# Cross-attention and routed experts on one core: ranks, scatters and pads moved between their neighbours

## The chip, the cores and the metric

One core of a Trainium2 chip runs the whole program. Its engines are PE (matrix products), DVE (vector), ACT (activations), POOL (GpSimd, which also issues the indirect transfers) and SP, which issues most of the plain transfers. The metric is the device time of one execution in microseconds (us); the kernel before takes 1188.9 us, the median of 3 runs between 1187.2 and 1188.9.

## The reference, cut to what matters

The input `x` is 8 batches of 256 tokens of 512 numbers; each batch has a context of 256 rows that serves as keys and as values.

```python
q = layernorm(x) @ Wq.T
s = coef * (q @ ctx.T);  s -= max(s)
s = where(s < 54th largest of the row, -inf, s)      # keep 54 of 256
x = x + (softmax(s) @ ctx) @ Wo.T
h = layernorm(x)
p = softmax(h @ gate_w.T)                            # 16 experts
w, ids = top_k(p, 6);  w /= sum(w)
y = sum over the 6 chosen experts of  w_e * (silu(h @ g_e.T) * (h @ u_e.T)) @ w2_e.T
x = x + y + the same form once with a shared expert twice as wide (no weight)
```

All products are made to float32 accuracy from pairs of rounded parts: every operand is split into a high part (a rounding copy) and a low part (the difference), and three products are summed.

## The kernel before, in words

**Attention by batches.** Every engine has its own program order, written out by hand as a function `iteration(i)`. Step `i` of PE holds the probabilities' transposes and the attention of batch `i-1`, its output product, the scores of batch `i+1`, the transposes and queries of batch `i+2`, the router's logits of batch `i-2` and, for the batches 0 to 3, half of the shared expert on the tokens of batch `i-2`. In the same step DVE looks for the 54 largest scores of batch `i` (`first_round`, `top_round`, `masked_probs`), adds the residual of batch `i-1`, takes the statistics of its second layer norm and ends with the router of batch `i-2`, whose last signal is `sel_ready`.

**Sorting the tokens.** `ranks(b)` on PE counts, by products with a triangle of ones, how many earlier tokens chose each expert. `positions(b, part)` on DVE makes the row numbers from it, in four parts, and signals `idx_ready`. `scatter(b, t)` on POOL then issues 6 indirect transfers for each 128 tokens: 12 for a batch, each a copy of the normalized tokens to their expert's region of `sorted_dram`. In step `i` this is done for batch `i-3`.

**POOL's step.** POOL also splits the context (`split_ctx_n`, `split_ctx_t`) and takes the roots of the variances (`root1`, `root2`). `root2(i-1)` releases ACT's `ln2_apply(i-1)`. On ACT the instructions behind it are `router_exp(i-2)`, `shared_silu(i-2, 1)` and so on, in this order. The order on POOL before:

```python
if within(i): split_ctx_n(i)
...
if within(i - 1): root2(i - 1)
if within(i + 2): split_ctx_t(i + 2)
...
if within(i - 3): scatter(i - 3, 0)
if within(i + 3) and i >= 0: root1(i + 3)
...
if within(i - 3): scatter(i - 3, 1)
```

**The blocks.** After the steps come blocks of 128 rows in three groups: 8 blocks with the shared expert's first half (`gate_up(0)`, `bridge(n)`), then the routed blocks, each loaded from `sorted_dram`, then 16 blocks for the shared expert's second half. A block on PE is the transposes of the next block's tokens (`block_transpose`), the transposes of the block before it (`hidden_transpose`), `gate_up` and the `down` of the block before. The transposes of the first routed block stand in `bridge(7)` and wait for its load.

**What the first sorted load waits for.** SP fills the tail of each of the 16 regions with zeros (a pad, whose row is only known when the last batch is counted), one more block behind the last region, and loads weight set 2, all ahead of the first sorted load. That load waits until every pad and every scatter has landed. DVE computes the output's row numbers (`rows_y`, 8 wide operations) between two blocks of the bridge. POOL splits each expert's weights in two when a slot becomes free.

Of the kernel before, what the change touches and what calls it, by code (L numbers as in the profile page):

```python
# [33 lines left out]
P = 128  # L34
# [12 lines left out]
INSIDE = 4  # L47
# [9 lines left out]
OUT_BEHIND = 4  # L57
FILLS = BATCH - 1
# [14 lines left out]
LOWEST = -3.0e38  # L73
SENTINEL, TAKEN = -1.0, -2.0
# [34 lines left out]
def xattn_moe(nc, x, ctx_n, ctx_t, wq_t, wo_t, beta_q, beta_k, gate, log_tau, gate_w_t,  # L109
              w13, w2, sw13, sw2, out):  # L110
    with ExitStack() as stack:
# [171 lines left out]
        ps_rank = ps[:, 2, HPAD:HPAD + TPB * EXPERTS].rearrange("p (t e) -> p t e", e=EXPERTS)  # L283
        ps_tot = ps[:, 2, HPAD + TPB * EXPERTS:HPAD + (TPB + 1) * EXPERTS]
# [79 lines left out]
        padded = sem("padded")  # L364
        rank_mm = sem("rank_mm")
# [89 lines left out]
        def _(sp):  # L455
# [88 lines left out]
            for m in range(1, UNROLL):  # L544
                sp.dma_start(sorted_dram[bass.ds(row + m * P, P), :], zeros).then_inc(padded, 16)
            sp.wait_ge(w_ready, 1 + READY)
            sp.dma_start(raw[:, 0:W13], w13_v[:, 1, :]).then_inc(set2_in, 16)
            load_down(raw[:, W13:WSET], w2_v, 1, set2_in)
# [12 lines left out]
            sp.wait_ge(padded, 16 * (EXPERTS + UNROLL - 1))  # L561
# [3 lines left out]
            with sp.Fori(FIRST_ROUTED, FIRST_ROUTED + 1) as g:  # L565
                for j in range(UNROLL):
                    load_sorted(g * UNROLL + j, j, first=True)

# [4 lines left out]
            with sp.Fori(FIRST_ROUTED + 1, FIRST_SPARE) as g:  # L573
                load_group(g)
            used = load_used(sp)
# [18 lines left out]
        def _(pe):  # L594
# [105 lines left out]
            def shared_gate_up(b, t):  # L700
# [4 lines left out]
                else:  # L705
                    reached(pe, shid_ready, s)
                for c in range(KC):
# [36 lines left out]
            def block_transpose(n, j):  # L744
# [3 lines left out]
                if isinstance(n, int) and n == 0:  # L748
                    pe.wait_ge(shid_ready, 2 * INSIDE)
                else:  # L750
# [27 lines left out]
            def down(n, j, off):  # L778
                pe.wait_ge(ht_lo, n + 1)
                if isinstance(n, int) and n < 2:  # L780
                    pe.wait_ge(x1_ready, TILES)
                else:
# [10 lines left out]
            def ranks(b):  # L793
                reached(pe, sel_ready, b + 1)
                reached(pe, rank_taken, b)
                reached(pe, rexp_ready, b + 1)
                if inside(b + 1):
                    reached(pe, sht_lo_ready, 2 * (b + 1) + 1)
                else:
                    reached(pe, sy_added, 2 * INSIDE)  # L800
                pe.matmul(ps_rank[:, 0, :], upper[:, :], sel[:, 0, :], start=True, stop=True)
                pe.matmul(ps_rank[:, 1, :], upper[:, :], sel[:, 1, :], start=True, stop=False)
                pe.matmul(ps_rank[:, 1, :], ones[:, :], sel[:, 0, :], start=False, stop=True)
                for t in range(TPB):
                    mm = pe.matmul(ps_tot, ones[:, :], sel[:, t, :], start=t == 0, stop=t == TPB - 1)
# [33 lines left out]
            def iteration(i):  # L839
                if within(i - 1):  # L840
                    transpose_probs(i - 1)
                if within(i - 2):
# [19 lines left out]
                if within(i - 3):  # L862
                    ranks(i - 3)
# [71 lines left out]
        def _(act):  # L935
# [197 lines left out]
            tokens_hi(2, 2)  # L1133
            gate_silu(1)
            router_exp(BATCH - 1)
# [24 lines left out]
        def _(dve):  # L1160
# [134 lines left out]
            def positions(b, part):  # L1295
                if part == 0:
                    dve.wait_ge(rank_mm, b + 1)
                    if within(b + 1):
                        dve.wait_ge(lg_mm, b + 2)
                    kstep.order()  # L1300
                    kstep.did(dve.tensor_tensor(posn[:, :, :], ps_rank, posbase[:, :].unsqueeze(1).broadcast_to([P, TPB, EXPERTS]),
# [4 lines left out]
                elif part == 1:  # L1306
                    kstep.order()
                    dve.tensor_tensor(posbase[:, :], posbase[:, :], ps_tot, ALU.add).then_inc(rank_taken, 1)
# [66 lines left out]
            def iteration(i):  # L1375
                if within(i + 1):
                    queries_lo(i + 1, 1)
                if within(i - 1):
                    lo(pt[1], ps_pt, pt[0], pt_hi, i, pt_lo)
                if within(i):  # L1380
                    dve.wait_ge(sc_taken, i + 1)
                    first_round(i)
                if inside(i - 2):
# [3 lines left out]
                if within(i):  # L1387
                    top_round(i, 1)
                    top_round(i, 2)
# [30 lines left out]
                if within(i - 3):  # L1420
                    positions(i - 3, 0)
                    positions(i - 3, 1)
# [5 lines left out]
                if within(i - 3):  # L1428
                    positions(i - 3, 2)
                if within(i):  # L1430
                    masked_probs(i)
                if within(i - 3):
                    positions(i - 3, 3)
                if within(i):
# [129 lines left out]
            tokens_lo(2, 2)  # L1564
            hidden(1)
            iteration(BATCH + 1)
# [63 lines left out]
            half_t = TILES // 2  # L1630
            wide = flat_x2[:, 0:half_t * TOPK * (EXPERTS - 1)].rearrange("p (r e) -> p r e", e=EXPERTS - 1)
            shape = [P, half_t * TOPK, EXPERTS - 1]
            for half in range(2):
                part = idx[:, half * half_t:(half + 1) * half_t, :].rearrange("p t k -> p (t k)")
                rows = rows_y[:, half * half_t:(half + 1) * half_t, :].rearrange("p t k -> p (t k)")
                step.order()
# [276 lines left out]
```

## Time and profile before

| | before |
|---|---|
| runs, median of 3 | 1188.9 us |
| profiled execution, own time | 1183.1 us |
| its span | 1181.2 us |
| PE busy | 1112.7 us, 94% of the span |
| DVE busy | 562.8 us, 48% |
| ACT busy | 321.0 us, 27% |
| POOL busy | 577.5 us, 49% |
| TensorE clock granted, mean of the span | 0.975 |

The page says that PE is busy nearly all the time, so that time is lost or won where PE waits, and where its clock is low after a wait. The clock row of the page is below 9 tenths only in the slices 8, 9 and 12, that is from 207 to 266 us and from 325 to 354 us.

### The profile page before, as it was taken

The numbers are of one execution on the slowest core, as the hardware profiler recorded it, in microseconds if no ns is written. First come the engines' busy times: TensorE is split into PE (matmuls) and PEld (weight loads), VectorE is DVE, ScalarE is ACT, GpSimd is POOL, SyncE is SP. The second block draws the span as 40 slices with busy tenths as digits, with TensorE's granted clock in tenths as the row PEclk, the third lists the DMA queues.
The fourth block names the chain that finished last, engine by engine and source line by source line (L and its number), as shares of the span: only waits on it lengthen the run. The fifth ranks groups of instructions, "written<-read, shape, count | busy, mean of one in ns | idle before, by whom it ended". The sixth has DMA issues, their size and how long they took to land.

```text
span 1181.2 us, 24628 instructions
## 1 busy us (share of the span) xinstructions
PE 1112.7 (94%) x6782; PEld 1036.9 (88%) x6783; DVE 562.8 (48%) x1442; ACT 321.0 (27%) x597; POOL 577.5 (49%) x368
## 2 busy tenths in 40 slices
PE   5789999868949999999999999999999999999998
PEld 4689999758949999999999999999999999899997
DVE  4887788774633434343333434333343333343333
ACT  3455455323302222221222222122222222121221
POOL 3552455566567315342405325315489888674400
PEclk9999999869969999999999999999999999999999
DMA  8286469657774444244244243342497996987721
GB/s 303 76 321 230 154 248 390 257 205 291 268 257 132 151 155 154 82 145 159 76 154 155 81 155 132 104 146 90 146 254 199 212 230 162 201 179 162 175 89 45
DMA packets 91208, 210.36 MB, mean 178 GB/s; under 512 B 10416, under 2 KB 10416, under 8 KB 88608
## 3 DMA queue, kind: packets, MB, share of 16 engines
q0 software_dynamic: 27024, 83.57, 25.7%
q1 hardware_dynamic: 48880, 98.51, 24.6%
q10 hardware_dynamic: 15264, 27.79, 6.4%
q8 instruction: 19, 0.31, 0.1%
q14 instruction: 21, 0.17, 0.0%
HBM read 113.76 MB, written 96.08 MB: 178 GB/s over the span
## 4 chain that ended last, share of the span: by engine, by line
PE 69%; POOL 2%; DMA 2%; issue 1%; DVE 0%; SPq 0%; ACT 0%; DVEq 0%; ACTq 0%; POOLq 0%
PE ps L765 39%; PE ps L788 21%; PE ps L753 5%; PE ps L775 3%; POOL sorted_dram L1727 2%; DMA sorted_dram<-xn_all,idx 1%; DMA acc<-y_dram,rows_y 0%; DMA y_dram<-arena 0%; DMA arena<-sorted_dram 0%; DVE tail L1167 0%; DVE acc L1479 0%; DVE arena L1485 0%; ACT tail L939 0%; SPq L550 0%; ACTq L1033 0%
## 5 line engine op out<-in xcount | busy, mean ns | idle before, releaser
L765 PE MATMUL ps<-slots,tail 128*128 (+1 forms) x3120 | 533.9, 326 | 0.0
L765 PEld LDWEIGHTS ps<-slots,tail 128*128 128x128 f32 x3120 | 499.9, 189 | 0.0
L788 PE MATMUL ps<-slots,tail 128*128 (+1 forms) x1170 | 290.5, 393 | 6.1 <-DVE tail L1167 6.1
L788 PEld LDWEIGHTS ps<-slots,tail 128*128 128x128 f32 x1170 | 216.8, 189 | 44.5 <-DVE tail L1167 6.8
L939 ACT ACTIVATE tail<-ps 128x512 fp32r<-128x512 f32 (+2 forms) x276 | 140.7, 558 | 298.2 <-PE ps L753 277.7
L1801 POOL CAST slots<-raw 128x4352 fp32r<-128x4352 f32 x16 | 62.9, 3934 | 307.1 <-PE ps L788 292.3
L1167 DVE TENSOR_TENSOR tail<-ps,tail 128x512 fp32r<-128x512 f32 (+2 forms) x276 | 165.6, 639 | 61.8 <-ACT tail L939 61.5
L1473 DVE SCALAR_TENSOR_TENSOR arena<-arena,weight,ps 128x352 f32<-128x352 f32 x106 | 61.5, 580 | 269.1 <-ACT arena L1029 269.1
L1845 POOL DMA_INDIRECT acc<-y_dram,rows_y x96 | 148.8, 1550 | 54.1 <-issue 30.6
L1029 ACT ACTIVATE arena<-ps 128x352 f32<-128x352 f32 x130 | 60.3, 464 | 412.6 <-PE ps L765 412.6
L1803 POOL TENSOR_TENSOR slots<-raw,slots 128x4352 fp32r<-128x4352 f32 x16 | 153.5, 9592 | 1.4
L1485 DVE COPY arena<-ps 128x512 f32<-128x512 f32 x106 | 73.3, 691 | 104.9 <-PE ps L788 104.9
L1727 POOL DMA_INDIRECT sorted_dram<-xn_all,idx x72 | 73.8, 1025 | 44.9 <-issue 26.8
L753 PEld LDWEIGHTS ps<-ident,arena 128*128 128x128 f32 x520 | 63.5, 139 | 33.5 <-DMA arena<-sorted_dram 11.7
L753 PE MATMUL ps<-ident,arena 128*128 128x128 f32 x520 | 78.6, 274 | 14.2 <-DMA arena<-sorted_dram 10.9
L775 PE MATMUL ps<-ident,arena 128*128 128x128 f32 x390 | 64.2, 274 | 0.3 <-DVE arena L1470 0.3
L635 PE MATMUL ps<-slots 128*128 128x256 f32 x384 | 51.8, 296 | 8.2 <-DVE slots L1167 8.2
L635 PEld LDWEIGHTS ps<-slots 128*128 128x128 f32 x384 | 50.2, 204 | 9.6 <-DVE slots L1167 6.3
L673 PE MATMUL ps<-slots,tail 128*128 128x512 f32 x192 | 48.5, 411 | 9.2 <-DVE tail L1167 6.8
L673 PEld LDWEIGHTS ps<-slots,tail 128*128 128x128 f32 x192 | 37.9, 200 | 17.9 <-DVE tail L1167 7.4
L775 PEld LDWEIGHTS ps<-ident,arena 128*128 128x128 f32 x390 | 47.0, 142 | 0.8 <-DVE arena L1470 0.5
L1470 DVE TENSOR_TENSOR arena<-arena,ps 128x352 f32<-128x352 f32 x24 | 12.5, 521 | 55.7 <-ACT arena L1029 55.7
(169 smaller groups left out, 846.8 us busy)
## 6 DMA issues: line engine op xcount, KB each, us to landing
y_dram<-zeros SPq DMA_DIRECT2D x14, 2048.0 KB, 14.0
arena<-sorted_dram SPq DMA_DIRECT2D x106, 264.0 KB, 2.7
y_dram<-arena ACTq DMA_DIRECT2D x106, 256.0 KB, 2.1
raw<-w POOLq DMA_DIRECT2D x14, 1408.0 KB
raw<-w POOLq DMA_DIRECT2D x28, 256.0 KB
arena<-xn_dram SPq DMA_DIRECT2D x24, 256.0 KB, 4.4
sorted_dram<-zeros SPq DMA_DIRECT2D x17, 264.0 KB, 3.1
acc<-x SPq DMA_DIRECT2D x8, 512.0 KB, 8.6
```

The costliest lines, as they stand in the source:

```text
L635: mm = pe.matmul(ps_qo[:, j, :], w, a, start=n == 0, stop=n == len(prods) - 1)
L673: mm = pe.matmul(ps_proj[t], o, w, start=n == 0, stop=n == len(prods) - 1)
L753: mm = pe.transpose(ps_bx[:, c, :], xb[j][:, c * P:(c + 1) * P], ident[:, :])
L765: mm = pe.matmul(bank, a[:, c, :], slots[:, bass.ds(off + at, INNER)], start=c == 0 and part == 0 and w == 0, stop=c == KC - 1 and part == 1)
L775: mm = pe.transpose(ps_ht[:, c, :], hid[:, c * P:(c + 1) * P], ident[:, :])
L788: mm = pe.matmul(ps_y[j % 2], a[:, c, :], slots[:, bass.ds(off + at, D)], start=c == 0 and part == 0 and w == 0, stop=c == HC - 1 and part ...
L939: act.activation(dst, src, ACT.Copy).then_inc(done, 1)
L1167: dve.tensor_tensor(dst, src, f32(high), ALU.subtract).then_inc(done, 1)
L1485: dve.tensor_copy(ys[j % 2], ps_y[j % 2]).then_inc(y_taken, 1)
L1727: pool.indirect_dma_start(sorted_dram[:, :], bass.IndirectOffsetOnAxis(idx[:, 2 * b + t, k:k + 1], 0), rows_out[b % XN2S][:, t, :], None). ...
L1803: pool.tensor_tensor(slots[:, at + WSET:at + SLOT], raw[:, :], f32(slots[:, at:at + WSET]), ALU.subtract)\
L1845: pool.indirect_dma_start(acc[:, t, :], None, y_dram[:, :], bass.IndirectOffsetOnAxis(rows_y[:, t, k:k + 1], 0), compute_op=ALU.add)\
```

## The change

It moves instructions on five engines. `ranks(i-3)` goes to the beginning of PE's step and `positions(i-3, ...)` to the beginning of DVE's, with the ranks of the batches 0 to 5 in another PSUM bank; on POOL the two halves of the scatter go ahead of and behind `split_ctx_n(i)`, both ahead of `root2(i-1)`, and no scatter waits for the one before. On SP 12 pads are written ahead of the first two sorted loads, 4 and the spare block's behind them, and weight set 2 as well. The output's row numbers go between the first routed blocks, and the split of set 2 waits for them.

```diff
+        rank_at = [(6, INNER)] * (BATCH - 2) + [(3, 0), (2, HPAD)]
...
-            for e in range(EXPERTS):
+            def pad(e):
...
+            for e in range(EARLY_PADS):          # 12
+                pad(e)
...
-            sp.wait_ge(padded, 16 * (EXPERTS + UNROLL - 1))
+            sp.wait_ge(padded, 16 * EARLY_PADS)
...
                     load_sorted(g * UNROLL + j, j, first=True)
+            for e in range(EARLY_PADS, EXPERTS):
+                row = pad(e)
+            sp.wait_ge(w_ready, 1 + READY)
+            sp.dma_start(raw[:, 0:W13], w13_v[:, 1, :]).then_inc(set2_in, 16)
...
# TensorE
                 if within(i - 1):
                     transpose_probs(i - 1)
+                if within(i - 3):
+                    ranks(i - 3)
...
             transpose_x2(BATCH - 1, 1)
+            ranks(BATCH - 2)
             block_transpose(2, 0)
+            logits(BATCH - 1)
             gate_up(1, 1, 0)
-            ranks(BATCH - 2)
-            logits(BATCH - 1)
             down(0, 0, 0)
+            ranks(BATCH - 1)
             bridge(2)
-            ranks(BATCH - 1)
# VectorE
                     lo(pt[1], ps_pt, pt[0], pt_hi, i, pt_lo)
+                if within(i - 3):
+                    positions(i - 3, 0)
+                    positions(i - 3, 1)
                 if within(i):
                     dve.wait_ge(sc_taken, i + 1)
                     first_round(i)
+                if within(i - 3):
+                    positions(i - 3, 2)
...
                     top_round(i, 1)
+                if within(i - 3):
+                    positions(i - 3, 3)
...
+                for part in range(*ROW_PARTS[j:j + 2]):      # 0, 2, 5, 8, 8
+                    output_rows(part // 4, part % 4)
# GpSimd
-                    if within(b - 1):
-                        pool.wait_ge(scattered[(b - 1) % XN2S], ((b - 1) // XN2S + 1) * (16 * TPB * TOPK))
...
+                if within(i - 3):
+                    scatter(i - 3, 0)
                 if within(i):
                     split_ctx_n(i)
...
+                if within(i - 3):
+                    scatter(i - 3, 1)
                 if within(i - 1):
                     root2(i - 1)
...
+            scatter(BATCH - 3, 0, 0, 2)
             root2(BATCH - 1)
+            scatter(BATCH - 3, 0, 2)
+            scatter(BATCH - 3, 1)
...
+            pool.wait_ge(rows_y_ready, 2)
             split_into(2, 2 * SLOT)
```

POOL's instructions of step 5 before (`slots<-raw` are the splits, `rstd` and `shift` the root, `sorted_dram` the scatter):

```order
L1701 CAST slots<-raw 128x1024
L1703 TENSOR_TENSOR slots<-raw,slots 128x1024
L1707 TENSOR_TENSOR rstd<-ve,neghalf 128x2
L1709 TENSOR_TENSOR shift<-negm,rstd 128x2
L1693 CAST slots<-raw 128x1024
L1695 TENSOR_TENSOR slots<-raw,slots 128x1024
L1727 DMA sorted_dram<-arena,idx 35072x528 x12
```

The same step now:

```order
L1750 DMA sorted_dram<-arena,idx 35072x528 x6
L1726 CAST slots<-raw 128x1024
L1728 TENSOR_TENSOR slots<-raw,slots 128x1024
L1750 DMA sorted_dram<-arena,idx 35072x528 x6
L1732 TENSOR_TENSOR rstd<-ve,neghalf 128x2
L1734 TENSOR_TENSOR shift<-negm,rstd 128x2
L1718 CAST slots<-raw 128x1024
L1720 TENSOR_TENSOR slots<-raw,slots 128x1024
```

The 12 transfers stood behind the root and both splits; now all of them stand ahead of the root.

SP's instructions around the first sorted loads before, from the last region's pad on:

```order
L543 DMA sorted_dram<-zeros 128x528
L545 ISA
L545 DMA sorted_dram<-zeros 128x528
L547 DMA raw<-w 128x2816
L508 DMA raw<-w 128x512 x2
L508 DMA raw<-w 96x512
L565 UNCONDITIONAL_BRANCH
L550 TENSOR_LOAD row_tab
L550 ISA x2
L558 ISA
L558 DMA arena<-sorted_dram 128x528
```

SP's instructions now, from the twelfth pad on, up to the first sorted load:

```order
L547 DMA sorted_dram<-zeros 128x528
L569 UNCONDITIONAL_BRANCH
L554 TENSOR_LOAD row_tab
L554 ISA x2
L562 ISA
L562 DMA arena<-sorted_dram 128x528
```

Between a pad and the first sorted load nothing is issued any more; the weights' transfers and five of the pads stand behind the second load.

## Rows read from the trace of the kernel before

**Rows 1.** Chain that ended last, near 340 us: start, length, what

```profile
336.88 7.53 DMA sorted_dram<-xn_all,idx
...
348.05 1.12 PE ps L753 x4
```

**Rows 2.** Timeline of PE, 328 to 338 us: start, length, what, count [idle before]

```profile
332.90 4.21 PE L788 MATMUL ps<-slots,tail 128*128 128x512 f32 x9 [4.79 <-DVE tail L1167]
```

**Rows 3.** Timeline of SP: the pads; page part 6: their median time to landing

```profile
310.96 20.77 SPq L543 DMA_DIRECT2D sorted_dram<-zeros  x16
...
sorted_dram<-zeros SPq DMA_DIRECT2D x17, 264.0 KB, 3.1
```

**Rows 4.** Timeline of POOL, from batch step 3 to the last scatters

```profile
145.79 0.73 POOL L1707 TENSOR_TENSOR rstd<-ve,neghalf 128x2 f32<-128x2 f32 x1
...
196.85 0.72 POOL L1707 TENSOR_TENSOR rstd<-ve,neghalf 128x2 f32<-128x2 f32 x1 [5.71 <-DVE ve L1180]
...
205.07 1.05 POOL L1727 DMA_INDIRECT sorted_dram<-arena,idx  x1 [3.77 <-DVE idx L1319]
...
220.03 1.05 POOL L1701 CAST slots<-raw 128x1024 fp32r<-128x1024 f32 x1
221.17 2.38 POOL L1703 TENSOR_TENSOR slots<-raw,slots 128x1024 fp32r<-128x1024 f32 x1
...
323.06 2.06 POOL L1727 DMA_INDIRECT sorted_dram<-xn_all,idx  x1 [0.30 <-issue]
```

**Rows 5.** Timeline of DVE: steps 3, 5, 6 and 8, then a weight piece

```profile
133.94 0.15 DVE L1180 TENSOR_SCALAR ve<-mv 128x2 f32<-128x2 f32 x1
...
178.97 0.74 DVE L1194 MAX8 top<-arena 128x8 f32<-128x256 f32 x2
...
183.25 0.74 DVE L1210 MAX8 top<-arena 128x8 f32<-128x256 f32 x2
...
203.91 0.35 DVE L1319 TENSOR_REDUCE idx<-picked 128x12 int32<-128x192 f32 x1
...
204.34 0.52 DVE L1344 TENSOR_TENSOR raw<-raw,ps 128x352 f32<-128x352 f32 x1
...
212.61 0.74 DVE L1194 MAX8 top<-arena 128x8 f32<-128x256 f32 x2
...
279.30 0.19 DVE L1301 TENSOR_TENSOR posn<-ps,posbase 128x32 f32<-128x32 f32 x1 [0.41 <-issue]
...
280.62 0.35 DVE L1319 TENSOR_REDUCE idx<-picked 128x12 int32<-128x192 f32 x1
...
284.69 0.19 DVE L1291 TENSOR_TENSOR xn_all<-rexp,rwrec 128x32 f32<-128x32 f32 x1
...
322.99 1.29 DVE L1509 TENSOR_TENSOR slots<-raw,slots 128x1088 fp32r<-128x1088 f32 x1 [0.48 <-ACT slots L939]
```

**Rows 6.** Timeline of ACT, steps 5 and 8

```profile
197.96 1.52 ACT L957 ACTIVATE xn_all<-acc,shift,rstd 128x512 f32<-128x512 f32 x2 [0.41 <-POOL shift L1709]
...
202.10 0.44 ACT L1009 ACTIVATE rexp<-ps,rneg 128x16 f32<-128x16 f32 x2 [1.32 <-DVE rneg L1252]
...
203.85 0.46 ACT L985 ACTIVATE raw<-ps 128x352 f32<-128x352 f32 x1
...
280.37 1.52 ACT L957 ACTIVATE xn_all<-acc,shift,rstd 128x512 f32<-128x512 f32 x2 [3.17 <-POOL shift L1709]
```

**Rows 7.** Timeline of PE, steps 5 to 8

```profile
207.37 0.49 PE L725 MATMUL ps<-ident,raw 128*128 128x128 f32 x3
...
219.00 7.24 PE L673 MATMUL ps<-slots,tail 128*128 128x512 f32 x24 [2.47 <-DVE tail L1167]
...
238.01 5.20 PE L657 MATMUL ps<-tail,slots 128*128 128x256 f32 x24 [1.52 <-DVE tail L1167]
...
263.50 4.51 PE L657 MATMUL ps<-tail,slots 128*128 128x256 f32 x24 [1.52 <-DVE tail L1167]
```

**Rows 8.** Windows: stretch, busy of PE, PEld, DVE, ACT, POOL, clock, DMA share, GB/s

```profile
219.00:222.00 3.00, 3.00 (x7) 2.42 (x8) 2.82 (x12) 0.00 (x0) 2.84 (x3) 0.50 0.49 186
```

More of the change, by code:

```diff
@@ L540, in _ @@
             sp.wait_ge(pads_ready, 1)
-            for e in range(EXPERTS):
+            def pad(e):
                 row = sp.value_load(pad_tab[0:1, e:e + 1], min_val=e * REGION, max_val=e * REGION + TOKENS)
                 sp.dma_start(sorted_dram[bass.ds(row, P), :], zeros).then_inc(padded, 16)
[L544 to L548, printed above, removed]
+                return row
+            for e in range(EARLY_PADS):
+                pad(e)
             def row_of(n):
@@ L567, in _ @@
                     load_sorted(g * UNROLL + j, j, first=True)
+            for e in range(EARLY_PADS, EXPERTS):
+                row = pad(e)
+            sp.wait_ge(w_ready, 1 + READY)
+            sp.dma_start(raw[:, 0:W13], w13_v[:, 1, :]).then_inc(set2_in, 16)
+            load_down(raw[:, W13:WSET], w2_v, 1, set2_in)
+            for m in range(1, UNROLL):
+                sp.dma_start(sorted_dram[bass.ds(row + m * P, P), :], zeros).then_inc(spare_padded, 16)
+            sp.wait_ge(padded, 16 * EXPERTS)
             def load_group(g):
@@ L781, in down @@
                     pe.wait_ge(x1_ready, TILES)
+                    if n == 1:
+                        pe.wait_ge(rank_taken, BATCH - 1)
                 else:
@@ L1629, in _ @@
             add_tile(4, 0, INSIDE * TPB + 4)
[L1630 to L1636, printed above, removed]
-                step.did(dve.tensor_tensor(wide, part.unsqueeze(2).broadcast_to(shape),
-                                           blocks_m[:, 1:EXPERTS, 0].unsqueeze(1).broadcast_to(shape), ALU.is_ge))
-                step.order()
-                step.did(dve.tensor_tensor(wide, wide, skipped[:, 0:EXPERTS - 1].unsqueeze(1).broadcast_to(shape), ALU.mult))
-                step.order()
-                step.did(dve.tensor_reduce(shifts[half], wide, AX.X, ALU.add))
-                step.order()
-                dve.tensor_tensor(rows, part, shifts[half], ALU.add).then_inc(rows_y_ready, 1)
             for n in range(6, FIRST):
@@ L1649, in _, with output_rows @@
                 add_tile(n - 1, n - 1, INSIDE * TPB + n - 1)
+            half_t = TILES // 2
+            wide = flat_x2[:, 0:half_t * TOPK * (EXPERTS - 1)].rearrange("p (r e) -> p r e", e=EXPERTS - 1)
+            shape = [P, half_t * TOPK, EXPERTS - 1]
+            def output_rows(half, part):
+                chosen_at = idx[:, half * half_t:(half + 1) * half_t, :].rearrange("p t k -> p (t k)")
+                rows = rows_y[:, half * half_t:(half + 1) * half_t, :].rearrange("p t k -> p (t k)")
+                step.order()
+                if part == 0:
+                    step.did(dve.tensor_tensor(wide, chosen_at.unsqueeze(2).broadcast_to(shape),
+                                               blocks_m[:, 1:EXPERTS, 0].unsqueeze(1).broadcast_to(shape), ALU.is_ge))
+                elif part == 1:
+                    step.did(dve.tensor_tensor(wide, wide, skipped[:, 0:EXPERTS - 1].unsqueeze(1).broadcast_to(shape), ALU.mult))
+                elif part == 2:
+                    step.did(dve.tensor_reduce(shifts[half], wide, AX.X, ALU.add))
+                else:
+                    dve.tensor_tensor(rows, chosen_at, shifts[half], ALU.add).then_inc(rows_y_ready, 1)
             first = FIRST_ROUTED
@@ L1717, in root2, with scatter @@
                 root(b, ln2_var, ve2, negm2, rstd2, shift2, ln2_rstd)
-            def scatter(b, t):
-                if t == 0:
+            def scatter(b, t, first=0, last=TOPK):
+                if t == 0 and first == 0:
                     pool.wait_ge(idx_ready, b + 1)
-                    if within(b - 1):
-                        pool.wait_ge(scattered[(b - 1) % XN2S], ((b - 1) // XN2S + 1) * (16 * TPB * TOPK))
                     pool.wait_ge(sel_ready, b + 1)
                     step.alone()
-                for k in range(TOPK):
+                for k in range(first, last):
                     pool.indirect_dma_start(sorted_dram[:, :], bass.IndirectOffsetOnAxis(idx[:, 2 * b + t, k:k + 1], 0),
@@ L1750, in iteration @@
                     split_ctx_t(i + 2)
-                if i == -2:
-                    root1(i + 3)
-                if within(i - 3):
-                    scatter(i - 3, 0)
-                if within(i + 3) and i >= 0:
+                if within(i + 3) and i != -1:
                     root1(i + 3)
```

53 lines of the change are left out of this document (25 added, 28 removed).

## The prediction

> **What bounds the kernel now.** I read the page's busy shares first: PE is busy for 94% of the span, so the end is set by PE's work and its few waits. Next the chain of waits, followed back from the end: it is products down to 348.05, and before that, for the first time, something else, namely the last scatter, which takes 7.53 us from its start at 336.88 to its landing at 344.42 [rows 1]. From there to PE's transposes at 348.05 are 3.6 us, in which SP fetches the row number, issues the sorted load and it lands. Then PE's timeline before that point: `down(5)` starts at 332.90 after 4.79 us of idle behind DVE, which is making the output's row numbers, and runs 4.21 us [rows 2], at a low clock. Without both waits PE would be ready for the first sorted block at 328.1 + 2.1 = 330.2 us (2.1 is half of 4.21). So this place holds 348.05 - 330.2 = 17.9 us, and the change is aimed at it.
>
> The third view is the batch loop, steps 3 to 8, since the change also rewrites that. In step 5 PE has no wait; its second `shared_hidden` starts at 207.37 [rows 7] and needs DVE's product at 204.34 [rows 5], which needs ACT's silu at 203.85, which stands on ACT behind `ln2_apply` at 197.96 [rows 6], and this is released by POOL's `root2` at 196.85 [rows 4]. That chain has 207.37 - 204.86 = 2.5 us to spare. It is the number that matters.
>
> **POOL's new order in steps 3 to 5.** No work is added; 12 transfers now stand ahead of `root2`. POOL does not step over them: in step 3 the variance for `root1` was there at 134.1 [rows 5], but the root ran at 145.79 [rows 4], behind six transfers. When do the scatters start? DVE's `first_round`, two small operations and `top_round(1)` take 183.25 - 178.97 = 4.3 us, and the parts 0 to 2 of the positions 280.62 - 279.30 = 1.3, of which 0.1 is the router's [rows 5]. They now stand between each other, so `idx` is begun at 178.97 + 4.3 + 1.2 = 184.5. The first transfer follows it by 205.07 - 203.91 = 1.2 [rows 4, 5]: 185.7. Twelve take 220.03 - 205.07 = 15.0, so six 7.5; the split behind them takes 223.55 - 220.03 = 3.5 [rows 4]. POOL is therefore at 193.2, 196.7 and, with the other six, 204.2, and `root2` runs there instead of at 196.85: 7.35 us late. ACT's `ln2_apply` starts at 205.3. ACT's 1.32 us wait for the router's maximum [rows 6] disappears, as the maximum has long been there; the silu then starts 203.85 - 197.96 - 1.32 = 4.6 us behind, at 209.9, and DVE's product ends 204.86 - 203.85 = 1.0 later. PE is held at 210.9 instead of 207.37: 3.5 us.
>
> After such an idle PE is slow: behind 2.47 us of idle [rows 7] the granted clock was 0.50 for 3.0 us, the lower level of 1.2 GHz [rows 8], which costs 1.5 us of full-speed work. The next scatter starts relative to the next step's transposes, so nothing is caught up: 5.0 us a step, 15.0 us for steps 3, 4 and 5. Bounds: no clock loss at all, 10.5; the whole of the following 3 us product and its neighbours slow, 6.5 a step, 19.5.
>
> The Trainium skill (TensorE: Matmul & The Clock Gate, Architectural detail) says that the queues of ScalarE and VectorE are strictly first in, first out, and GpSimd's as well. The trace's root at 145.79 behind six transfers agrees. It is the rule that speaks against this change: by it the 12 transfers delay the root and the root delays the silu; were it not so, the loop would cost nothing and the result would be the first rival below.
>
> **Steps 6 and 7.** No shared expert is left here, and the router of ACT and DVE, which stands behind `ln2_apply`, holds up the next attention product. Step 6: DVE starts `first_round` at 212.61 [rows 5]; plus 1.2, plus 3.7 (4.3 less one subtraction of 0.6), is 217.5, plus 1.2 is 218.7; plus 15.0 and 3.5 is 237.2 for `root2`, 1.1 more for ACT: 238.3. From there to `sel_ready` are 284.88 - 280.37 = 4.5 us, as in step 8 [rows 5, 6]: 242.8. `ranks` now waits for it, and a set of transposes, some 1.2 us at the low clock (twice what four cost at the full one, by the 0.49 for three in rows 7), stands between it and the attention product: 244.0 against 238.01 [rows 7], 6.0 us later. Step 7: DVE's low part behind `sel_ready` is done at 243.4; plus 1.2, plus 3.1 (4.3 less two operations of 0.6), plus 1.2, plus 18.5, plus 1.1, plus 4.5, plus 1.2 gives 274.2 against 263.50, 10.7 us in all. A saving is in this already: the positions fall into DVE's idle time ahead of the context product. Bounds: 8.5 (transposes at full speed, a smaller gap) and 12.5. Step 8 is not hurt: only two transfers stand ahead of its root.
>
> **The end of the sort.** Positions from here are on the old time axis. POOL has ten transfers left when `root2(7)` is done (280.3, just ahead of ACT at 280.37 [rows 6]), then 24; the last starts 33 x 1.25 = 41.3 later, at 321.6, against 336.88. Waits for the earlier batch are gone. Two of DVE's weight pieces will fall on transfers: the one at 322.99 made a transfer 2.06 us long instead of 0.96 [rows 4, 5], so the last starts at 323.8. It lands some 4 us after its start, if it fares as a pad does (3.1 from the issue [rows 3], and 1 of its own), or 7.5 as the last one before: 327.8 to 331.3. The pads start at 310.96, behind a load that waits for a block; 16 take 20.77, so 12 take 15.6, and they land 3.1 later [rows 3]: 329.7, and I add 0.4, an estimate, for a small wait of PE for the tokens of batch 7, now ahead of `logits`: 330.1. Pads and scatters are about level. Taking 330.6, a little behind both, and the 3.6 us from before, the first sorted block is begun at 334.2 instead of 348.05, and the gain is 13.8. Bounds: the scatters at their worst, 334.9 (13.1); PE itself at 330.6, if both land early, 17.4, plus 1.5 us of clock.
>
> The Trainium skill (SBUF — State Buffer, Who interferes with whom) says that a DVE operation with two SBUF inputs and a GpSimd operation exclude each other, and the second waits in full. The 2.06 us transfer began 0.07 us after that DVE operation and fits. By the rule, those of DVE's wide row operations that have two SBUF inputs cost the last scatters time too; my sum has them gone, since it counts 1.25 us for a transfer.
>
> **The rest, near nothing.** The wide row operations held PE for 4.79 us in the bridge [rows 2]; now they are in three pieces of about 2.3 us in DVE's free time between routed blocks. Down to nothing if covered, 1.5 if each piece delays the low part. Weight set 2 is loaded behind four pads more, and POOL's split of it waits for the rows; the first expert's blocks cover it, and if they did not, the price would be the delay. The third sorted load stands behind the weights in SP's queue: 0 to 1.5. I take 0.3 for all. The new bank's waits for `rank_taken` are met by work that DVE does long before.
>
> **The sum.** 15.0 + 10.7 - 13.8 + 0.3 = +12.2 us. On the profiled execution's own time of 1183.1 us that is 1195.3; the median of the runs stands 5.8 us above that execution, so 1188.9 + 12.2 = 1201.1. I take 1201 us.
>
> **Rivals.** *The loop costs nothing.* Its place is `root2` of steps 3 to 7: if the scatters and the split are over when the variance is ready, only the end's gain is left, 1188.9 - 13.8 = 1175. The point from which it decides: the first transfer of step 5 would have to start by 196.85 - 18.5 = 178.3, but DVE's positions do not begin before 178.97. For it is only that my order of DVE may be read too late. Chance 0.14.
> *Only the steps without the shared expert lose.* If the silu had some 3 us more slack in steps 3 to 5 than the 2.5 I read, that part falls to zero or to the clock alone: 1188.9 + 10.7 - 13.8 + (0 to 5) = 1186 to 1191. Against it is the fixed order on ACT. Chance 0.10.
> *The forecast*, both losses in full: chance 0.76, own range 1194 to 1209 (10.5 + 8.5 - 13.8 = 5.2 at the low end, 19.5 + 12.5 - 13.1 + 1.5 = 20.4 at the high one).
>
> **How the numbers follow.** The range leaves out the first rival and the forecast's rare ends: 1187 to 1209. A measurement of this kernel tells about 0.2% from no change, 1186.5 to 1191.3. Faster: the first rival and a little of the second, 0.15. Same: most of the second, 0.09. Slower: 0.76.
>
> **What would show it.** In the changed profile: in steps 3, 4 and 5 POOL's `root2` directly behind six transfers, with no idle before it; PE waiting about 3.5 us for DVE's product `shid` three times, and then at half clock; the two attention products of steps 6 and 7 starting 19 to 27 us later than before in all; PE's wait for the first sorted load 3 to 5 us instead of 10.9; no 4.79 us wait in the bridge. It would be wrong if POOL's root has idle time before it, if PE does not wait in the shared expert, or if the first sorted load is still 10 us late.

## The result, and the profile after it

The changed kernel takes 1200.61 us (median of 7 runs, 1193.32 to 1202.38), the kernel before 1187.55 us (7 runs, 1185.77 to 1188.9). The ratio is 1.0106 with a 95% interval of 1.0084 to 1.0128: slower by 13.1 us, or 1.1%. The profiled execution of the changed kernel is the 1200.61 one, with a span of 1199.0 us; that of before took 1183.1. So the two profiles are 17.5 us apart and the medians 13.1; experiment 6 comes to the 4.4 us between these.

The page of the changed kernel: busy time, then PE's row and its clock in 40 slices.

```profile
PE 1118.5 (93%) x6782; PEld 1040.8 (87%) x6783; DVE 562.5 (47%) x1442; ACT 320.6 (27%) x597; POOL 574.4 (48%) x368
...
PE   5779899765998999999999999999999999999998
...
PEclk9989999976899999999999999999999999999999
```

PE is busy 5.8 us longer than before for the same products; its mean clock is 0.973, where it was 0.975. The rest of the 17.8 us of span is waiting. The clock is below 9 tenths in the slices 9 to 11, from 240 to 330 us, that is from step 6 to the first blocks, and in slice 3 (60 to 90 us), which experiment 6 comes to.

What PE waited for (columns: total us, times, longest), the changed kernel:

```profile
PE ps L741 <- DVE raw L1364: 8.1, 3, 2.9
...
PE ps L823 <- DVE arena L1313: 7.5, 1, 7.5
PE ps L823 <- DVE xn_all L1313: 5.9, 1, 5.9
...
PE ps L619 <- DVE acc L1265: 4.6, 1, 4.6
...
PE ps L770 <- DMA arena<-sorted_dram: 3.7, 1, 3.7
...
PE ps L807 <- DVE tail L1189: 1.5, 2, 1.2
```

L741 is the transpose of the shared expert's hidden values: it waits three times for DVE's product, once in each of steps 3, 4 and 5. L823 is `ranks` at the beginning of steps 7 and 8, which waits there for the router's choice of the step before. These three lines, with the low clock behind them, are the price. The gain stands in L770: the first sorted block waits 3.7 us for its load. Before, it waited 10.9, as this row of that kernel's waits shows:

```profile
PE ps L753 <- DMA arena<-sorted_dram: 10.9, 1, 10.9
```

L807 is `down`, and its 4.79 us wait in the bridge [rows 2] is gone.

Step 5 on POOL, the row of the first transfer and then the splits, the second six transfers and the root:

```profile
199.58 1.05 POOL L1750 DMA_INDIRECT sorted_dram<-arena,idx  x1 [13.20 <-DVE idx L1339]
...
206.96 1.05 POOL L1726 CAST slots<-raw 128x1024 fp32r<-128x1024 f32 x1
208.10 2.40 POOL L1728 TENSOR_TENSOR slots<-raw,slots 128x1024 fp32r<-128x1024 f32 x1
210.65 1.00 POOL L1750 DMA_INDIRECT sorted_dram<-arena,idx  x1 [0.16 <-issue]
...
218.04 0.73 POOL L1732 TENSOR_TENSOR rstd<-ve,neghalf 128x2 f32<-128x2 f32 x1
```

DVE made the variance that the root works on at 211.54. Its row in the changed kernel, and then that of the same step before:

```profile
211.54 0.16 DVE L1202 TENSOR_SCALAR ve<-mv 128x2 f32<-128x2 f32 x1
```

```profile
196.61 0.16 DVE L1180 TENSOR_SCALAR ve<-mv 128x2 f32<-128x2 f32 x1
```

The root runs at 218.04 with no idle before it, because it stands behind twelve transfers and a split. That is 6.5 us behind the row of the variance. Before, POOL had 5.71 us of idle and ran the root 0.24 us behind that row [rows 4], so the root is 6.3 us late.

How this reaches PE, through ACT, DVE and then PE itself:

```profile
219.16 1.52 ACT L979 ACTIVATE xn_all<-acc,shift,rstd 128x512 f32<-128x512 f32 x2 [6.68 <-POOL shift L1734]
...
223.74 0.46 ACT L1007 ACTIVATE raw<-ps 128x352 f32<-128x352 f32 x1
```

```profile
224.24 0.52 DVE L1364 TENSOR_TENSOR raw<-raw,ps 128x352 f32<-128x352 f32 x1 [1.59 <-ACT raw L1007]
```

```profile
201.39 5.75 PE L687 MATMUL ps<-slots,tail 128*128 128x512 f32 x24 [0.31 <-DVE tail L1189]
...
224.81 0.90 PE L741 MATMUL ps<-ident,raw 128*128 128x128 f32 x3 [2.57 <-DVE raw L1364]
225.37 4.12 PE L649 MATMUL ps<-slots 128*128 128x256 f32 x24
...
262.35 4.36 PE L671 MATMUL ps<-tail,slots 128*128 128x256 f32 x24
...
292.22 4.73 PE L671 MATMUL ps<-tail,slots 128*128 128x256 f32 x24
...
299.33 7.33 PE L687 MATMUL ps<-slots,tail 128*128 128x512 f32 x24 [1.94 <-DVE tail L1189]
...
364.65 1.12 PE L770 MATMUL ps<-ident,arena 128*128 128x128 f32 x4 [3.66 <-DMA arena<-sorted_dram]
```

ACT's normalisation waits 6.68 us for POOL, the silu stands behind it, DVE's product behind the silu, and PE behind that. The 24 scores of L649 then take 4.12 us; in the step before the same product takes 3.11, with a granted clock of 1.00 from 187.8 to 191.0. The windows (stretch; busy of PE, PEld, DVE, ACT, POOL; clock; DMA share; GB/s) show the clock behind four such waits:

```profile
224.00:229.00 5.00, 4.19 (x25) 4.19 (x26) 3.90 (x20) 1.19 (x3) 0.00 (x0) 0.66 1.05 406
261.00:266.50 5.50, 5.11 (x33) 5.11 (x33) 5.43 (x26) 2.35 (x5) 0.00 (x0) 0.62 1.04 403
291.00:296.50 5.50, 5.24 (x31) 5.24 (x32) 2.27 (x9) 0.60 (x1) 2.00 (x2) 0.55 0.93 362
299.00:307.00 8.00, 7.67 (x28) 6.14 (x28) 1.93 (x4) 0.00 (x0) 0.00 (x0) 0.79 0.06 22
```

Last, the chain of waits up to the first sorted block (start, us, what):

```profile
358.38 2.66 DMA sorted_dram<-zeros
...
361.89 2.71 DMA arena<-sorted_dram
```

Here a scatter stood before [rows 1]. Now the last of the twelve pads is the last to land.

**Where the time went.** The start of the same PE instruction in both profiles, and what each stretch adds. The attention product of step `i` stands near its beginning, so a line holds the loss of the step before.

| up to | before | after | adds | the loss of |
|---|---|---|---|---|
| attention product of step 3 | 112.62 | 118.28 | +5.7 | steps 0 to 2 |
| of step 4 | 146.26 | 157.09 | +5.2 | step 3 |
| of step 5 | 179.90 | 194.22 | +3.5 | step 4 |
| of step 6 | 213.51 | 232.44 | +4.6 | step 5 |
| of step 7 | 238.01 | 262.35 | +5.4 | step 6 |
| of step 8 | 263.50 | 292.22 | +4.4 | step 7 |
| `gate_up(0)` | 279.05 | 309.62 | +1.9 | step 8 |
| first sorted block | 348.05 | 364.65 | -14.0 | first blocks |
| end of the span | 1181.2 | 1199.0 | +1.2 | sorted blocks |

The first line is not of the change: it is one DVE operation in step 1 that took 5 us, treated in experiment 6. Kernel 2 below has the changed kernel's steps 0 to 2; a profile of it without that event reaches the attention product of step 3 at 112.89. The other lines sum to +12.1.

### The profile page after: what moved, and what is told of

The parts are those of the page before. It is cut to its first block, busy times and chain, and to the rows that moved or that the text cites. A ratio compares the mean times of both kernels' runs of the same rounds, so it can differ in the third digit from the quotient of the medians.

```text
span 1199.0 us, 24615 instructions
## 1 busy us (share of the span) xinstructions
PE 1118.5 (93%) x6782; PEld 1040.8 (87%) x6783; DVE 562.5 (47%) x1442; ACT 320.6 (27%) x597; POOL 574.4 (48%) x368
## 4 chain that ended last, share of the span: by engine, by line
PE 78%; POOL 7%; DVE 5%; issue 4%; ACT 2%; DMA 2%; SPq 1%; POOLq 0%; DVEq 0%; ACTq 0%
PE ps L782 40%; PE ps L807 22%; POOL sorted_dram L1750 5%; PE ps L770 5%; PE ps L792 3%; PE ps L649 3%; PE ps L687 1%; POOL slots L1728 1%; PE ps L619 1%; DVE slots L1189 1%; PE ps L671 1%; SPq L546 1%; PE ps L728 1%; DVE tail L1189 1%; ACT slots L961 1%
## 5 line engine op out<-in xcount | busy, mean ns | idle before, releaser
L807 PE MATMUL ps<-slots,tail 128*128 (+1 forms) x1170 | 288.5, 391 | 1.5 <-DVE tail L1189 1.5
L807 PEld LDWEIGHTS ps<-slots,tail 128*128 128x128 f32 x1170 | 215.7, 188 | 39.2 <-DVE tail L1189 1.6
L1750 POOL DMA_INDIRECT sorted_dram<-xn_all,idx x72 | 71.2, 989 | 76.5 <-DVE idx L1339 56.4
L770 PEld LDWEIGHTS ps<-ident,arena 128*128 128x128 f32 x520 | 63.3, 139 | 27.5 <-issue 8.6
L770 PE MATMUL ps<-ident,arena 128*128 128x128 f32 x520 | 78.7, 274 | 8.2 <-issue 4.3
L649 PE MATMUL ps<-slots 128*128 128x256 f32 x384 | 54.9, 307 | 8.1 <-DVE slots L1189 8.1
L687 PE MATMUL ps<-slots,tail 128*128 128x512 f32 x192 | 51.4, 429 | 11.3 <-DVE tail L1189 8.9
L649 PEld LDWEIGHTS ps<-slots 128*128 128x128 f32 x384 | 53.4, 215 | 9.5 <-DVE slots L1189 6.2
```

The source lines that it names most:

```text
L649: mm = pe.matmul(ps_qo[:, j, :], w, a, start=n == 0, stop=n == len(prods) - 1)
L687: mm = pe.matmul(ps_proj[t], o, w, start=n == 0, stop=n == len(prods) - 1)
L770: mm = pe.transpose(ps_bx[:, c, :], xb[j][:, c * P:(c + 1) * P], ident[:, :])
L807: mm = pe.matmul(ps_y[j % 2], a[:, c, :], slots[:, bass.ds(off + at, D)], start=c == 0 and part == 0 and w == 0, stop=c == HC - 1 and part ...
L1750: pool.indirect_dma_start(sorted_dram[:, :], bass.IndirectOffsetOnAxis(idx[:, 2 * b + t, k:k + 1], 0), rows_out[b % XN2S][:, t, :], None). ...
```

## The experiments

**Theory:** the root of the second normalisation, some 6 us late behind twelve transfers and a split, is the whole loss; the scatters' new place alone would cost nothing. **Rivals:** the loss lies in the ranks' and positions' new place or bank; or the new order of the tail costs and the loop does not. Four kernels tell these apart; the kernel before took 1187.77 us beside them (15 runs, 1184.37 to 1193.33).

**1. The root and both splits ahead of all twelve transfers.** The rest is the changed kernel.

```diff
-                if within(i - 3):
-                    scatter(i - 3, 0)
                 if within(i):
                     split_ctx_n(i)
...
-                if within(i - 3):
-                    scatter(i - 3, 1)
                 if within(i - 1):
                     root2(i - 1)
...
+                if within(i - 3):
+                    scatter(i - 3, 0)
+                    scatter(i - 3, 1)
```

> The changed kernel, but in each batch step GpSimd does the split, root2, the other split and root1 first, and all 12 transfers of the scatter behind them; ranks, positions and the end of the sort stay as changed. Theory (the transfers ahead of root2 are the loss): root2 has idle time before it again, PE's waits for the shared expert's product in steps 3 to 5 (8.1 us in the changed kernel) and for sel_ready in steps 6 and 7 (5.9 and 7.5) are gone or under 1 us each, the gain of about 14 us at the first sorted block stays: 1174 to 1178 us. Rival (the ranks and positions at the step's beginning are the loss, since PE now waits for sel_ready and DVE's rounds come later): the waits in steps 6 and 7 stay, 1190 us or more.

Measured: 1178.26 us (1177.41 to 1179.32), ratio 0.9915 (0.9888 to 0.9943). Step 5 on PE:

```profile
215.91 0.49 PE L741 MATMUL ps<-ident,raw 128*128 128x128 f32 x3
...
246.10 0.20 PE L823 MATMUL ps<-sel,upper 128*128 128x16 bf16 x1 [1.62 <-DVE xn_all L1313]
```

The transpose has no wait and takes 0.49 us instead of 0.90, and `ranks` waits 1.6 us instead of 5.9. From the attention product of step 3 to that of step 8 are 269.69 - 119.56 = 150.1 us, against 150.9 before and 173.9 in the changed kernel. So the root's place holds 23.8 us, a little more than the 23.0 that the loop lost. The ranks, the positions and the new bank, which are as in the changed kernel here, are seen in what is left: steps 3 to 5 take 34.2 us each, where they took 33.6, and step 7 takes 22.6 instead of 25.5. They cost 0.6 us in each of three steps, and over steps 3 to 7 the loop is still 0.75 us shorter than before. As the cause of the loss that rival falls. Two details missed the expectation: the time is 0.3 us above its upper end, and the waits for the router in steps 6 and 7 are 1.6 and 1.7 us, not under 1.

**2. The root between the two halves of the scatter.**

```diff
-                if within(i - 3):
-                    scatter(i - 3, 1)
                 if within(i - 1):
                     root2(i - 1)
+                if within(i - 3):
+                    scatter(i - 3, 1)
                 if within(i + 2):
                     split_ctx_t(i + 2)
```

> The changed kernel, but root2 stands between the split and the scatter's second half in each batch step, so six transfers instead of twelve are ahead of it. Theory: after six transfers and the split GpSimd is free at about the time the variance is ready (196.7 against 196.8 in step 5, 229.8 against 229.2 in step 6), so at most 1 us a step is lost: 1174 to 1179 us. If the delay is in proportion to the transfers ahead of the root (a slower queue, not a late start), half the loss stays: 1186 to 1190 us.

Measured: 1175.1 us (1168.69 to 1177.95), ratio 0.9883 (0.9846 to 0.9921); measured again on another chip it took 1175.44 (1170.3 to 1178.74), ratio 0.99 (0.9871 to 0.9929). It is faster than the changed kernel and than the one before. On POOL in step 5:

```profile
192.29 1.05 POOL L1750 DMA_INDIRECT sorted_dram<-arena,idx  x1 [9.04 <-DVE idx L1339]
...
204.45 0.72 POOL L1732 TENSOR_TENSOR rstd<-ve,neghalf 128x2 f32<-128x2 f32 x1 [1.23 <-DVE ve L1202]
...
205.61 1.06 POOL L1750 DMA_INDIRECT sorted_dram<-arena,idx  x1 [0.16 <-issue]
```

Six transfers and the split are over 1.23 us before the root can start; in steps 3 to 6 this margin is 0.9 to 1.3 us, in step 7 it is 0.2. From the attention product of step 3 to that of step 8 this kernel takes 151.0 us, as before (150.9). So half the scatter fits into POOL's idle time ahead of the root, and the whole scatter doesn't.

**3. The changed loop with the old tail** (pads, weights and row numbers as before).

```diff
-            for e in range(EARLY_PADS):
-                pad(e)
+            for e in range(EXPERTS):
...
+                sp.dma_start(sorted_dram[bass.ds(row, P), :], zeros).then_inc(padded, 16)
...
-                for part in range(*ROW_PARTS[j:j + 2]):
-                    output_rows(part // 4, part % 4)
```

> The changed kernel's batch steps, ranks, positions and scatters, but the end of the sort as before: all 17 pads and weight set 2 ahead of the first sorted load, the output's row numbers in the bridge, no wait for them on GpSimd. Theory: the loss of some 25 us in the loop stays, the scatters end early, but the pads and the weights' issue now decide, and the 4.8 us wait behind the row numbers is back; the first sorted block comes some 8 us sooner after the bridge's start than before: 1203 to 1207 us. Rival (the earlier scatters are the whole gain): 1200 us, like the changed kernel.

Measured: 1208.24 us (1207.29 to 1212.62), ratio 1.0179 (1.0148 to 1.0211): +20.5 us, a microsecond over the expectation's end. Its waits:

```profile
PE ps L730 <- DVE raw L1353: 8.3, 3, 3.0
...
PE ps L812 <- DVE xn_all L1302: 6.8, 1, 6.8
PE ps L812 <- DVE arena L1302: 6.7, 1, 6.7
PE ps L759 <- DMA arena<-sorted_dram: 6.7, 1, 6.7
PE ps L796 <- DVE tail L1178: 6.3, 3, 4.8
```

The five new waits of the loop are all here, and with them the two old ones of the tail: for the first sorted load, shorter than the 10.9 of before, and behind DVE's row numbers (4.8).

**4. The old loop with the changed tail.**

```diff
+            for e in range(EARLY_PADS):
+                pad(e)
...
+                for part in range(*ROW_PARTS[j:j + 2]):
+                    output_rows(part // 4, part % 4)
```

> The kernel before with only the changed end of the sort: 12 pads ahead of the first two sorted loads, 4 pads, the spare block's and weight set 2 behind them, the row numbers between the first routed blocks, and GpSimd's wait for them. Theory: no loss in the loop; the scatters still end late (their last start was 336.9), only a little sooner since the wide row operations no longer block them, so the gain is 3 to 5 us: 1182 to 1185 us. Rival (the pads and loads ahead of the first sorted load were the bound): 1174 us.

Measured: 1181.2 us (11 runs, 1177.12 to 1186.52), ratio 0.9937 (0.9917 to 0.9956): 6.6 us gained, where 3 to 5 were expected. The first sorted load is waited for longer than before, and the chain says why:

```profile
PE ps L766 <- DMA arena<-sorted_dram: 13.3, 1, 13.3
```

```profile
343.04 2.73 DMA sorted_dram<-xn_all,idx
```

The pads are early, but in the old loop more transfers are left over, and the last scatter now ends the wait. In the bridge 4.8 us of wait are saved, and 2.1 of low clock by the prediction's reckoning; 2.4 of them are waited again here (13.3 for 10.9). In the stretch that the tail is about, the two halves need each other: from `gate_up(0)` to the first sorted block the profiles take 69.0 us before, 66.0 with the loop alone, 64.4 with the tail alone and 55.0 with both, so 3.0 and 4.6 us are gained singly and 14.0 together. The medians don't show this: +20.5 and -6.6 add up to +13.9, and +13.1 was measured, but their intervals reach 2 to 4 us to either side. The profiled execution here is the longest of the eleven; its rows show 4.6 us gained up to the first sorted block and 2.0 lost behind it, so where the whole of the 6.6 comes from is not shown. With the root in its right place the pair gains 9.5 to 12.7 us.

**5. Where the first wait of the better kernel comes from.** It still waits 3.3 us for the first sorted load, behind the pads. Kernel 2 with 8 pads ahead of it instead of 12, beside kernel 2 itself; the kernel before took 1187.33 us beside these (11 runs, 1182.3 to 1190.7).

```diff
-EARLY_PADS = 12
+EARLY_PADS = 8
```

> The kernel with root2 between the two halves of the scatters, unchanged, as the mark for the two runs beside it: 1172 to 1178 us.

> As the kernel with root2 between the scatters, but 8 pads instead of 12 ahead of the first sorted loads. Theory (the pads are the last to land there): each pad takes SP 1.3 to 1.4 us, so the first sorted loads go out up to 5.4 us earlier, bounded by the last scatter and by PE; PE's wait of 3.3 us for them falls to 0 to 1, the time by 2.5 to 3.5 us against the run beside it. Rival (the scatters are level with the pads): the wait stays at 2.5 us or more and the time changes by less than 1. Second rival: the four pads more ahead of the weights of set 2 delay them, a wait for slots appears in the routed blocks, and the time is the same or longer.

Measured: 1176.18 us (1173.13 to 1180.54) against 1175.44, no gain. PE's first and third sorted blocks, and the chain ahead of the third:

```profile
332.29 0.66 PE L770 MATMUL ps<-ident,arena 128*128 128x128 f32 x4 [1.11 <-DMA arena<-sorted_dram]
...
350.95 1.11 PE L770 MATMUL ps<-ident,arena 128*128 128x128 f32 x4 [5.12 <-DMA arena<-sorted_dram]
```

```profile
344.03 6.88 DMA arena<-sorted_dram
```

The wait that the theory named fell from 3.4 to 1.1 us, and a scatter now ends it instead of a pad. But the time is given back two blocks later: the third sorted load stands in SP's queue behind four more pads and the weights. It starts at 344.03 instead of 341.47, takes 6.88 us, and PE, which is there earlier than in kernel 2, waits 5.12 us for it. So the theory's forecast of 2.5 to 3.5 us gained failed. The second rival expected the price in the weights; it came from the same queue, but through the load behind them.

**6. The early collision.** In the changed kernel's profile, and in those of kernels 1 to 4, one of DVE's operations in step 1 takes 4.2 to 5.2 us. The rows of the changed kernel, DVE and POOL, and the row of kernel 4, which has the old loop:

```profile
62.27 5.16 DVE L1254 SCALAR_TENSOR_TENSOR arena<-arena,thr 128x256 f32<-128x256 f32 x1
```

```profile
62.07 5.08 POOL L1757 TENSOR_TENSOR slots<-raw,slots 128x2240 fp32r<-128x2240 f32 x1 [2.65 <-ACT slots L961]
```

```profile
63.78 4.16 DVE L1241 TENSOR_TENSOR thr<-top,negmax 128x2 f32<-128x2 f32 x1
```

The DVE operation has two SBUF inputs, starts 0.2 us behind GpSimd's subtraction of 2240 columns and ends 0.3 us behind it; PE's scores then wait 4.6 us for an operation of DVE that stands behind it (L619 in the waits). Kernel 4 does in these steps just what the kernel before does, so the change did not bring the event. A second profile of the kernel before:

> The kernel before, unchanged, looked at once more. Theory (the early collision is chance and belongs to both kernels): the GpSimd subtraction of 2240 columns starts while one of DVE's operations of step 1 is due, a DVE row of about 4 to 5 us stands under it, and PE's scores of the next step wait 2 to 5 us for DVE. Rival (the change brought it): the GpSimd row and DVE's do not meet, no DVE row of over 3 us near 60 to 70 us, as in the profile that was shown of before.

It took 1183.52 us, with no such row. So the theory's sign was missing here, but with one execution that does not speak for the rival: kernel 4 speaks against it. In the first profile of before DVE's operation ran from 63.82 to 64.30 and the subtraction began at 64.42, missing it by 0.1 us. Kernel 2 had the collision in its first profile (1175.1 us) and not in its second (1170.3), with the same instructions; the attention product of step 3 begins at 118.29 in the one and at 112.89 in the other. So one kernel can run with it or without it, and it is worth some 5 us. But those two profiles are from two chips: kernels 1 to 4 ran on one and all have it, and the later profiles of before, kernel 2 and kernel 5 ran on the other and have none. Whether the chip decides or each execution by itself was not isolated. For the second speaks that on the first chip, where its profile with the collision took 1175.1 us, kernel 2 took 1168.69 in one of its five executions. Both profiles of before are without it, at 1183.1 and 1183.5, below the median of 1187.3; that before has it in its slower executions is likely by its range of 1182.3 to 1190.7, but no profile shows it. To take it away, kernel 2 with the subtraction in 8 pieces:

```diff
-                pool.tensor_tensor(low, src, f32(high), ALU.subtract).then_inc(first_lo, 1)
+                pieces = 1 if half == 0 else 8
+                size = src.shape[-1] // pieces
+                for q in range(pieces):
+                    part = slice(q * size, (q + 1) * size)
+                    op = pool.tensor_tensor(low[:, part], src[:, part], f32(high[:, part]), ALU.subtract)
+                op.then_inc(first_lo, 1)
```

> As the kernel with root2 between the scatters, but GpSimd's one early subtraction of 2240 columns is done in 8 pieces of 280. Theory (DVE waits for one GpSimd operation at a time): DVE's operation that falls on it takes at most some 1.3 us instead of 4.7 to 5.2, PE's wait of 4.5 us for DVE in that place goes, and the time falls by 3 to 4.5 us against the run beside it. Rival (GpSimd keeps the place between its operations as long as it has one queued): the DVE row stays at about 5 us and the time does not change.

Measured: 1173.73 us (1171.72 to 1174.93) against 1175.44 (1170.3 to 1178.74). POOL and DVE in step 1:

```profile
61.29 6.39 POOL L1761 TENSOR_TENSOR slots<-raw,slots 128x280 fp32r<-128x280 f32 x8 [1.04 <-ACT slots L961]
```

```profile
62.88 0.98 DVE L1254 SCALAR_TENSOR_TENSOR arena<-arena,thr 128x256 f32<-128x256 f32 x1
...
63.79 1.00 DVE L1254 SCALAR_TENSOR_TENSOR arena<-arena,thr 128x256 f32<-128x256 f32 x1
```

They meet, and DVE waits for one piece only: 1.0 us instead of 5.16. The mechanism is as the theory says. The time gained, 1.7 us in the median, is less than the 3 to 4.5 expected, and the two ranges overlap, so that a gain over kernel 2 is not shown; the longest of six executions is 3.8 us shorter, and the spread 3.2 us instead of 8.4. It has the lowest median of all, with a ratio of 0.9883 (0.9858 to 0.9909) to the kernel before.

The Trainium skill (SBUF — State Buffer, Who interferes with whom) says that a DVE instruction with two SBUF inputs contends with a GpSimd instruction that reads SBUF, that the lock on the shared ports is exclusive, and that the order of issue decides which of the two is blocked. The 5.16 us row behind a 5.08 us one, and the 1.0 us rows behind pieces of 6.39 / 8 = 0.8 us, agree with it.

## Why the prediction was right, point by point

**The forecast** was 1201 us from a sum of +12.2; measured were 1200.61 and +13.1. Without the first line, the differences in the table come to +12.1. The parts are not as close as that: steps 3 to 5 were put 1.7 us too high and steps 6 and 7 0.9, step 8 1.9 too low and the rest 0.9. These misses cancel, so that the last microsecond of the agreement is luck; the mechanism and the size of the three large terms are not.

**POOL's order: right.** No idle stands before the root. The root of step 5 was to run at 204.2. It ran at 218.04, with PE by then 14.1 us behind (its transposes of the probabilities in step 5 start at 191.04 instead of 176.94), so at 203.9 on the old axis. For step 6, 237.2 plus PE's delay of 18.75 is 255.95, and it ran at 255.71. Against the variance the root is 6.3 us late instead of 7.35, since the variance too is made 0.8 us later in its step.

**Steps 3 to 5: the mechanism right, both terms mis-sized, and one cost left out.** 15.0 us were forecast, 13.3 measured (5.2, 3.5 and 4.6). The wait of 3.5 us was 2.95, 2.55 and 2.57. Part of the delay is not seen at that wait because PE comes to it 0.6 us later in its step than before: the output product stands 0.3 us for DVE's `tail` in each of these steps (0.31 at 201.39 above), and kernels 1 and 2, which have the root in time, keep this and take 0.6 us a step more than before. Left out was this: the positions were given a cost where POOL waits for them, and none on DVE, where they stand ahead of the low part of the attention's output. That it is they that make this 0.6, and not the ranks or the bank that moved with them, is argued from the order and not isolated. The clock's share was put at 1.5 a step. In step 5 the scores took 4.12 us for 3.11, the transposes 0.90 for 0.49: 1.4. In step 4 it was 0.1, as these rows of PE show, and the granted clock was 1.00:

```profile
187.79 0.55 PE L741 MATMUL ps<-ident,raw 128*128 128x128 f32 x3 [2.55 <-DVE raw L1364]
188.09 3.11 PE L649 MATMUL ps<-slots 128*128 128x256 f32 x24
```

Step 5 is then 2.57 + 0.6 + 1.4 = 4.6, and step 4 is 2.55 + 0.6 + 0.1 = 3.3 of 3.5. The prediction's rule that PE is slow after such an idle failed in this step; the bounds of the term, 10.5 and 19.5, held.

**Steps 6 and 7: right.** 10.7 forecast (6.0 and 4.7), 5.4 + 4.4 = 9.8 measured. The wait stands where it was put, at `ranks`, with 5.9 and 7.5 us.

**"Step 8 is not hurt": wrong**, by 1.9 us. The prediction looked only at what POOL's order does there. But PE's output product, behind a wait of 1.94 us in both kernels, took 7.33 us, at a granted clock of 0.79 over that stretch; before, it took 5.74, at 1.00. The longer waits ahead of it, 7.5 us at `ranks`, are the likely reason.

**The end of the sort: right.** -13.8 forecast, -14.0 measured. The first sorted block starts at 364.65 - 30.57 = 334.08 on the old axis, forecast 334.2; the last transfer at 353.68 - 30.57 = 323.1, forecast 323.8. Pads and scatters were called level. The pads decide: the last lands at 358.38 + 2.66 = 361.04, which is 330.5 on the old axis, for 329.7. Two transfers are lengthened by DVE's weight pieces, as forecast, but by 1.2 us in all (1.65 and 1.46 us long) instead of 2.2. One of them, POOL, then DVE:

```profile
339.83 1.65 POOL L1750 DMA_INDIRECT sorted_dram<-xn_all,idx  x1 [0.30 <-issue]
```

```profile
339.36 1.29 DVE L1529 TENSOR_TENSOR slots<-raw,slots 128x1088 fp32r<-128x1088 f32 x1 [0.48 <-ACT slots L961]
```

The prediction took the rule on the shared ports for any GpSimd operation; as given in experiment 6, it holds for one that reads SBUF. That the lock is what holds a transfer is not shown, only that the longer ones began less than 0.7 us behind such a piece. PE's wait of 3.7 us lies in the forecast 3 to 5, and the bridge's wait is gone.

**The rest: 0.3 forecast, 1.2 measured.** Two idle times stand in the first sorted blocks, for which the profile shows no cause, of 0.84 us at 401.72 and this one:

```profile
387.38 0.63 PE L770 MATMUL ps<-ident,arena 128*128 128x128 f32 x4 [1.17 <-issue]
```

Kernel 4 has both, 1.17 and 0.84 us (at 373.11 and 387.45); kernel 3 and the kernel before have neither. So the changed tail brings them; what PE waits for there is open.

**The rivals.** That the loop costs nothing was put at 1175 us, and once the root was moved 1175.1 came out. In that kernel the loop costs 0.1 us and the first sorted block comes 14.3 us sooner behind `gate_up(0)`, nearly as the rival says. It is the kernel the change should have been; as written, the order on POOL excluded it. The rival in which only steps 6 and 7 lose needed 3 us more slack, and falls with the three waits of L741. The low end of the forecast's range left out a bound of its own, the 17.4 us of gain if pads and scatters both land early; nothing hung on it.

**The profile as a mark.** The prediction took the 5.8 us between the profiled execution of before and the median as an offset to add at the end. The collision, worth about 5 us, was absent from that profile and present in the changed kernel's, whose execution is the median one. That the addition fits is luck: the offset seems to be this event, which nobody had seen, and the changed kernel's median execution has it too; had the change moved GpSimd's subtraction out of DVE's way, the same reasoning would have missed by 5 us.

## What to carry to other kernels

An engine whose queue is in order should run the short operation on which others wait ahead of the long batch of independent ones, and only as many of these may stand before it as fit into the idle time that the profile shows there: here six transfers and a split were over 1.2 us before the root could start, and twelve were not. A rearrangement of a tail that shows a loss can hold a gain beside it: the two parts singly made +20.5 and -6.6 us, and moving the one instruction turned 1.1% slower into 1.0 to 1.2% faster. Where wait lists of two profiles differ in a place that the change doesn't touch, look at a second profile of the same kernel before explaining it.

## What the runs showed of the hardware

A DVE operation with two SBUF inputs that takes 0.48 us on its own took 5.16 us when it began 0.2 us behind a GpSimd subtraction of 5.08 us. Two profiles of one kernel, from two chips, differ in whether this happens. Beside a subtraction in eight pieces, which takes 6.39 us itself, the operation takes 1.0 us. TensorE's clock behind a wait does not follow from the wait's length alone: behind 2.55 us of idle the scores ran in 3.11 us at a granted clock of 1.00, behind 2.57 us the same product took 4.12, at 0.66 over the stretch. An indirect transfer costs GpSimd 0.96 us and a gap of 0.30; one that began 0.5 us after a wide DVE operation of 1.29 us took 1.65.
